# A fused attention and mixture-of-experts kernel: the next batch's normalization and q, k, v projections placed at the end of each softmax-attention batch

## Chip, cores and metric

One core of one Trainium2 chip. The metric is the device time of one execution in microseconds, median of several runs. The hardware profiler took one more execution, from which all rows come. TensorE is called PE, VectorE DVE, ScalarE ACT, GpSimd POOL, and SyncE, which issues most DMAs, SP.

## What is computed

Input x is 4 batches of 512 tokens of 256 features, all float32. Four layers follow each other, each added to x after a layer norm:

```python
x = x + linear_attention(_layernorm(x))      # "attention A", chunks of 64, 16 heads of 16
x = x + moe(_layernorm(x))                   # 2 shared experts, 8 routed ones, top 2
x = x + softmax_attention(_layernorm(x))     # "attention B", below
x = x + moe(_layernorm(x))

# attention B, per batch of t = 512 tokens, H = 16 heads of D = 16
qkv = x @ qkv_w.T + qkv_b
q, k = _rope(q), _rope(k)                    # x * emb, a table of sines and cosines
scores = einsum('bhqd,bhkd->bhqk', q, k) / sqrt(D)
attn = softmax(where(causal, scores, -inf))
out = einsum('bhqk,bhkd->bqhd', attn, v) @ out_w.T + out_b
```

## The kernel before

Batches are worked through one after the other. For each batch the program of each engine is one attention stage and then one shared stage (the layer norm after the attention, the router's logits and ranks, and the two shared experts). After four batches the routed experts of all tokens follow. This happens twice: attention A with batches n = 0 to 3, then attention B with b = 0 to 3 (in the shared stage n = 4 to 7). The change is to attention B and its shared stages. All order is by hand: each engine runs its own written list, and semaphores tie the lists together. PE, DVE, ACT and POOL take their instructions strictly in the order written, so a wait holds everything that is behind it on its engine.

Matmul operands are split into a high and a low part (`fp32r`), and a product takes three passes (`PASSES`, with two feature halves six matmuls). A layer norm is numbered `q`. For one q, in this order: `statistics` (DVE L1045 to L1050, two tokens tiles per half, two halves), `rsqrt_ln` (POOL L650, once for each half), `normalized` (DVE L1059, four token tiles, the first two after the first POOL result), `turned_in` (PE L1578, eight transposes into two PSUM banks), `split_hi` (ACT L787) and `split_lo` (DVE L1066), which write the operand `xt`.

Attention B of batch b, on PE (`attention_b`, L1874): `qk_projected` four times (L1590, 6 matmuls of 512 columns each, for heads' half 0 or 1 and for k or q) and `v_projected` (L1596, four token tiles, 6 matmuls of 256 columns each). DVE takes each q or k out of its bank in `qk_out` (L1435, bias and rope), ACT and DVE split the first half (`half_high` L953, `half_low` L1427) into `ks`, and DMAs of SP and ACT copy rows of `ks` and constant edges into `stack`, four slots of eight heads' rows each (`first_stacked` L554, `rows_stacked` L548, `edges_stacked` L538, ACT's own L996 and L998). The first `stack` slot needs six DMAs, the last two of which wait for `half_low`. Three of the slots lie on the same bytes as `hs`, the hidden layer of the shared stage.

Then a loop over pairs of heads `tau` = 0 to 7, skewed: `scores_by_query` (L1937) gives scores whose row maxima DVE takes (`maxima`, L1448 to L1461); `turned_shifts` (L1917) and `shift_out` (DVE L1440) put the maxima back into the stack; `scores_by_key` (L1992) gives transposed scores, ACT takes exponentials (L971), POOL masks the diagonal blocks (L737), and `products_b` (L2012) multiplies with v, for two values of `tau` at a time. Scores and turned results share a ring of four banks (`ring`, `ORDER`). In the same loop POOL also adds the routed experts' results of the layer before into the x of batch b + 1 (`combined`, L708); `s_cb` counts it.

The end of the batch is one chain: last `products_b`, ACT's `raw_out` (L986), `turned_outputs` (PE L1949), `outputs_out` (DVE L1472, L1477), `turned_half` (PE L1959), `turned_high` (ACT L992), `turned_low` (DVE L1486), `output_projected(1)` (PE L1970), `residual` (DVE L1083 with the shared norm's `statistics` behind each half and `normalized` behind both), the shared stage's `turned_in`. PE fills its waits there with `unread` (L1610), matmuls of 512 columns that nobody reads: 4, 5, 6 and 16 of them.

In the shared stage (`shared`, L1758), PE runs `up(0)`, the turned logits, `up(1)`, `up(2)`, `down(0)`, the next batch's `turned_in`, `down(1)`, `ranks`, `down(2)`; DVE runs beside it the next batch's `statistics` and `normalized`, the routing, `hidden`, `low` (L1347), the next `split_lo`, `ranks_read` and the `residual` of the shared experts, after which it may start the next batch's `half_low`. POOL scatters the routed rows to DRAM (`rows_out`, L662, 8 indirect DMAs) at the start of the next batch.

## Time and profile before

| | us |
|---|---|
| runs | 873.96, 881.14, 872.28; median 873.96 |
| profiled execution, its own time | 878.27 |
| its span, first to last instruction | 876.5 |

The profiled execution's time is its span and 1.8 us around it. A line such as L1970 is a line of the kernel before. "x12" is a number of instructions. A chain row gives the start, the length and the work that the end had to wait for; a timeline row gives what an engine did, with the idle time before it and who ended that in brackets. PEclk is the granted clock of PE as a share of 2.4 GHz.

### The profile page before, as it was taken

What the parts mean: (1) busy time and instruction counts of PE and PEld (TensorE: products, weight loads), DVE (VectorE), ACT (ScalarE), POOL (GpSimd) and SP (SyncE); (2) the same over time, 40 slices, a digit from 0 to 9 for tenths busy, and PEclk for the clock granted to TensorE, in tenths of its full rate; (3) what the DMA queues carried; (4) which work ended last, traced back from release to release, by engine and by line L of the source; (5) the groups of instructions that cost most, each with busy time, mean ns of one, the idle gap of its engine ahead of it and who ended that gap; (6) DMA issues with size and microseconds to landing.
All of it is one profiled execution on the core that took longest, in us unless ns stands there. A gap on an engine that the chain in (4) does not pass through costs nothing.

```text
span 876.5 us, 16827 instructions
## 1 busy us (share of the span) xinstructions
PE 765.7 (87%) x5616; PEld 565.0 (64%) x5616; DVE 568.5 (65%) x1722; ACT 405.2 (46%) x908; POOL 282.4 (32%) x389
## 2 busy tenths in 40 slices
PE   6889899899889999888899898988898988899970
PEld 5768668677667888654457444844475445799860
DVE  5677577676665666468657872877487736555535
ACT  3655446447424555226634552537354532255531
POOL 2110513214242444214513442345225312334432
PEclk9999799999989999989999998999999999899995
DMA  9999303004013333325004510272015201434328
GB/s 274 284 284 291 118 14 98 2 4 143 13 62 91 110 111 110 115 64 178 25 1 127 181 30 1 62 225 53 1 40 139 64 2 35 129 110 122 111 68 286
DMA packets 61451, 91.58 MB, mean 104 GB/s; under 512 B 8120, under 2 KB 46008, under 8 KB 61368
## 3 DMA queue, kind: packets, MB, share of 16 engines
q1 hardware_dynamic: 54168, 71.23, 28.2%
q0 software_dynamic: 6816, 18.75, 6.6%
q8 instruction: 48, 0.79, 0.4%
q10 hardware_dynamic: 384, 0.52, 0.3%
q14 instruction: 35, 0.29, 0.1%
HBM read 36.60 MB, written 41.29 MB: 89 GB/s over the span
## 4 chain that ended last, share of the span: by engine, by line
PE 51%; DVE 11%; ACT 4%; DMA 3%; issue 3%; POOL 0%; SPq 0%; DVEq 0%; ACTq 0%
PE bank L1829 9%; PE bank L1849 7%; PE bank L1590 7%; PE bank L2012 5%; PE bank L1610 4%; PE bank L1937 3%; PE bank L1780 3%; PE bank L1992 2%; PE bank L1839 2%; PE bank L1897 2%; PE bank L1819 2%; DMA yg<-ytd 1%; DMA big<-ks 1%; DVE mx L1450 1%; PE bank L1970 1%
## 5 line engine op out<-in xcount | busy, mean ns | idle before, releaser
L696 POOL DMA_INDIRECT ytd<-ys,ydest x78 | 75.1, 962 | 132.9 <-ACT ys L928 129.8
L1829 PE MATMUL bank<-w_ex,xT 128*128 x468 | 94.7, 337 | 3.6 <-DVE xT L1385 2.0
L662 POOL DMA_INDIRECT xsd<-xf,sidx x64 | 63.6, 994 | 91.0 <-DVE sidx L1164 72.2
L1829 PEld LDWEIGHTS bank<-w_ex,xT 128*128 128x128 f32 x468 | 73.2, 188 | 9.6 <-issue 8.6
L1610 PE MATMUL bank<-ident 128*128 128x512 bf16 x318 | 79.0, 387 | 0.0
L1590 PE MATMUL bank<-xt,w_sg 128*128 128x512 f32 x288 | 74.1, 407 | 4.6 <-ACT xt L787 4.6
L1849 PE MATMUL bank<-w_ex,hT 88*128 x468 | 75.8, 298 | 2.7 <-ACT hT L921 2.2
L1849 PEld LDWEIGHTS bank<-w_ex,hT 88*128 88x128 f32 x468 | 60.4, 189 | 11.5 <-issue 9.9
L1590 PEld LDWEIGHTS bank<-xt,w_sg 128*128 128x128 f32 x288 | 53.1, 192 | 20.3 <-ACT xt L787 5.6
L650 POOL TENSOR_TENSOR rstd<-vl,cst 128x2 f32<-128x2 f32 x32 | 24.3, 759 | 126.7 <-DVE vl L1050 126.7
L1390 DVE TENSOR_TENSOR hT<-bank,hT 88x256 fp32r<-88x256 f32 x78 | 32.8, 421 | 44.7 <-ACT hT L921 44.7
L971 ACT ACTIVATE work<-bank 128x512 f32<-128x512 f32 (+1 forms) x96 | 45.2, 526 | 25.4 <-PE bank L1992 25.4
L1780 PE MATMUL bank<-w_sd,big 128*128 128x256 f32 x288 | 44.0, 310 | 8.0 <-DVE big L1347 8.0
L671 POOL TENSOR_SCALAR_AFFINE_SELECT work<-work 128x512 f32<-128x512 f32 x32 | 20.2, 638 | 93.3 <-ACT work L858 93.3
L1992 PE MATMUL bank<-big 64*128 64x512 f32 (+3 forms) x256 | 42.3, 367 | 8.7 <-ACT qk L971 5.5
L787 ACT CAST xt<-bank 128x512 fp32r<-128x512 f32 x32 | 17.2, 590 | 69.8 <-PE bank L1578 69.2
L936 ACT ACTIVATE work<-bank 128x176 f32<-128x176 f32 x78 | 24.8, 318 | 51.7 <-PE bank L1829 51.5
L1610 PEld LDWEIGHTS bank<-ident 128*128 128x128 bf16 x318 | 28.5, 99 | 31.0 <-issue 3.0
L1411 DVE TENSOR_TENSOR work<-bank,work 128x176 f32<-128x176 f32 x78 | 26.6, 341 | 32.9 <-ACT work L936 32.9
L928 ACT COPY ys<-bank 128x256 f32<-128x256 f32 x78 | 29.1, 373 | 39.7 <-PE bank L1849 39.7
L1897 PE MATMUL bank<-ident,neg 128*128 128x128 bf16 (+1 forms) x192 | 35.6, 243 | 12.5 <-DVE mx L1451 4.5
L1780 PEld LDWEIGHTS bank<-w_sd,big 128*128 128x128 f32 x288 | 40.7, 213 | 9.0 <-DVE big L1347 8.4
(234 smaller groups left out, 1847.2 us busy)
## 6 DMA issues: line engine op xcount, KB each, us to landing
xsd<-rowb SPq DMA_DIRECT2D x3, 5590.0 KB, 46.6
xg<-xsd SPq DMA_DIRECT2D x78, 130.0 KB, 2.2
yg<-ytd SPq DMA_DIRECT2D x5, 1024.0 KB, 6.9
big<-edge SPq DMA_DIRECT2D x32, 128.0 KB, 3.0
big<-xt SPq DMA_DIRECT2D x64, 64.0 KB, 2.1
big<-ks SPq DMA_DIRECT2D x56, 64.0 KB, 2.1
xd<-xb SPq DMA_DIRECT2D x6, 512.0 KB, 3.2
ex_raw<-in_gu_t SPq DMA_DIRECT2D x16, 176.0 KB
```

Source lines behind the costliest of these rows:

```text
L662: pool.indirect_dma_start(xsd, bass.IndirectOffsetOnAxis(sidx[:, n % 2, j, t:t + 1], 0), xf[:, t, :], None).then_inc(l_sc, 16)
L696: pool.indirect_dma_start(ytd, bass.IndirectOffsetOnAxis(ydest[:, j:j + 1], 0), ys[:, j % NYS, :], None).then_inc(l_ys[j % NYS], 16)
L971: nc.scalar.activation(probs_at(tau, a)[:, c:c + n], bank[:, NQB + (tau * NJ + y) % NKB, 0:n], ACT.Exp, scale=DK ** -0.5).then_inc(s_e, 1)
L1390: nc.vector.tensor_tensor(hT[0:IH, j % 2, 1], bank[0:IH, 4 + j % 2, 0:2 * P].rearrange("p (i n) -> p i n", i=2), hT[0:IH, j % 2, 0].bitcas ...
L1590: ins = nc.tensor.matmul(dst, weight(a, k), xt[:, c, k, :], start=(n == 0), stop=(n == 3 * KD - 1))
L1610: nc.tensor.matmul(bank[:, o, :], ident16[:, :], ident16[:, None, :].broadcast_to([P, 4, P]), start=True, stop=True, skip_group_check=True)
L1780: ins = nc.tensor.matmul(bank[:, t // 2, (t % 2) * D:(t % 2 + 1) * D], hs[:, 2 * i + a, t * P:(t + 1) * P], w_sd[:, c, i, :], start=(i == ...
L1829: ins = nc.tensor.matmul(bank[:, 2 + j % 2, 0:2 * I], xT[:, j % 2, a, k, :], w_ex[:, bass.ds(w + (c * KD + k) * 2 * I, 2 * I)], start=(n = ...
L1849: ins = nc.tensor.matmul(bank[:, 6 + j % 2, 0:D], hT[0:IH, j % 2, a, i, :], w_ex[0:IH, bass.ds(w + GU_W + (c * 2 + i) * D, D)], start=(n = ...
L1897: nc.tensor.matmul(bank[:, o, c:c + n * P].rearrange("p (n c) -> p n c", n=n), neg16[:, :], ident16[:, None, :].broadcast_to([P, n, P]), s ...
L1992: ins = nc.tensor.matmul(bank[:, o[a], c:c + L - kb * P], stack[part, tau % NSL, 0, kb * P:(kb + 1) * P], stack[part, tau % NSL, 1, kb * P ...
L2012: ins = nc.tensor.matmul(bank[row:row + 32, 7, kb * P:L], vp[:, kb, 2 * u + odd, 2 * a:2 * a + 2, :], probs_at(odd, place)[:, c0 + c:c0 + ...
```

## The change

For b = 0 to 2 the layer norm, the transposes and the q, k, v projections of batch b + 1 are issued in attention B of batch b, instead of in the shared stage behind it (norm) and at the head of batch b + 1 (projections). The first batch keeps its projections at its head. Between them the edits are:

- POOL runs the norm's two `rsqrt_ln` ahead of the mask (`tau` = 7, `y` = 2), DVE its `statistics`, `normalized` and `split_lo` ahead of the last `outputs` job, PE its `turned_in` behind `products_b(3, 0)`, ACT its `split_hi` ahead of the last `raw_out`.
- PE's `qk_projected` and `v_projected` stand where most `unread` matmuls were; 4 of the 31 stay. DVE's four `qk_out` stand behind the last `outputs` job, behind the last `half` job, between the first half of the `residual` and its statistics (`between`), and behind the second half's statistics and ahead of `normalized` (`behind`).
- The operand of the moved projections lies in `xt2`, the normalized tokens in `xnext` (the bytes of `ks`), the logits in `logits2`; banks are dealt out anew. `tau` = 0 uses the slot that `hs` doesn't cover, so its edge and high rows may be loaded during the shared stage; the three other edges and slots wait for its end as before, and stand behind the whole first slot in SP's list.

The diff, cut to its core (operands renamed, `at_slot` for `tau % NSL` and `ring_bank(k)` for `k % NQB` at each use are left out):

```diff
+QK_BANKS = ((2, 3, 4, 5), (4, 0, 1, 4))
+V_BANKS = ((6, 7), (2, 7))
...
+def ring_bank(k):
+
+    return (k + 2) % NQB
...
-    return 2 * n + 1
+    return 2 * n + 1 if n < B else 2 * n + 2 if n < 2 * B - 1 else 2 * n + 1
...
-    return 2 * B + 2 * b
+    return 2 * B + 2 * b - (b > 0)
...
+def at_slot(tau):
+
+    return (tau + NSL - 1) % NSL
...
         xt = at("xt", [P, 2, KD, L], F32R, at_byte["xt"])
+        xt2 = at("xt2", [P, 2, KD, L], F32R, W + 16384)
+        logits2 = at("logits2", [P, L], F32, W + 16384)[0:32, :]
+        xnext = at("xnext", [P, T, D], F32, at_byte["ks"])
...
+        def logits_of(n):
+
+            return logits2 if B <= n < 2 * B - 1 else logits1
+
+        def turned_to(q):
+
+            return xt2 if q in LATER_B else xt
+
+        def normal_to(q, t):
+
+            return xf[:, t, 0:D] if q in SHARED_LN else xnext[:, t, :] if q in LATER_B else xn[:, t, :]
...
             for b in range(B):
+                if b:
+                    sp.wait_ge(s_k, b * (NT * NJ))
+                else:
+                    sp.wait_ge(s_dn, ST * B)
+                edges_stacked(at_slot(0))
+                first_stacked(b)
                 sp.wait_ge(s_dn, ST * (B + b))
-                for i in range(NSL):
+                for i in range(NSL - 1):
                     edges_stacked(i)
-                first_stacked(b)
                 for tau in range(1, 4):
                     rows_stacked(b, tau)
                 if b < B - 1:
...
                 for tau in range(NT):
                     for y in range(0, NJ, 2):
+                        if b + 1 < B and (tau, y) == (NT - 1, 2):
+                            rsqrt_ln(ln_b(b + 1))
                         pool.wait_ge(s_e, b * (NT * NJ) + tau * NJ + y + 2)
                         for part in diagonal_blocks(tau, y):
...
@@ -767,8 +806,6 @@
             for b in range(B):
                 attention_b(b)
                 rsqrt_ln(ln_s(B + b))
-                if b + 1 < B:
-                    rsqrt_ln(ln_b(b + 1))
...
-                if not last:
+                if not last and n < B:
                     split_hi(ln_s(n) + 1)
...
                     k = RING_AT["half", half]
                     act.wait_ge(s_x, b * NR + k + 1)
-                    nc.scalar.copy(xt[:, 0, half, :], bank[:, k % NQB, :]).then_inc(s_th, 1)
+                    nc.scalar.copy(xt[:, 0, half, :], bank[:, ring_bank(k), :]).then_inc(s_th, 1)
 
                 half_high(0)
                 act.wait_ge(s_bh, 4 * b + 2)
-                nc.scalar.dma_start(*rows_pair(0, *HIGH_ROWS[2])).then_inc(l_st[0], 16)
+                nc.scalar.dma_start(*rows_pair(0, *HIGH_ROWS[2])).then_inc(l_st[at_slot(0)], 16)
                 act.wait_ge(s_bl, 2 * b + 1)
-                nc.scalar.dma_start(*rows_pair(0, *LOW_ROWS[0])).then_inc(l_st[0], 16)
-                v_out(0)
+                nc.scalar.dma_start(*rows_pair(0, *LOW_ROWS[0])).then_inc(l_st[at_slot(0)], 16)
+                if b == 0:
+                    v_out(0, 0)
                 nc.scalar.activation(spare[:, :], cst[:, C_ONE:C_ONE + 1], ACT.Exp)
-                v_out(1)
+                if b == 0:
+                    v_out(0, 1)
                 half_high(1)
...
                         weighted(b + 1, t - 3)
+                if b + 1 < B:
+                    split_hi(ln_b(b + 1))
                 raw_out(NQ - 1)
                 turned_high(1)
+                if b + 1 < B:
+                    for i in range(2):
+                        v_out(b + 1, i)
...
-            def residual(done, first, x, q, before, between=lambda: None):
+            def residual(done, first, x, q, before, between=lambda: None, behind=lambda: None):
 
                 semaphore, count = done
                 for i in range(2):
@@ -1088,6 +1133,7 @@
                     if q is not None:
                         dve.wait_ge(semaphore, count + i + 1)
                         statistics(q, i, x)
+                behind()
                 if q is not None:
                     normalized(q, x)
...
@@ -1332,15 +1378,14 @@
                 b = n % 4
                 last = b == B - 1
                 split_lo(ln_s(n))
-                if not last:
-                    if n < B:
-                        dve.wait_ge(l_x[(b + 1) % 2], 16 * ((b + 1) // 2 + 1))
-                    else:
-                        dve.wait_ge(s_cb, 8 * (b + 2))
+                if not last and n < B:
+                    dve.wait_ge(l_x[(b + 1) % 2], 16 * ((b + 1) // 2 + 1))
                     for h in range(2):
                         statistics(ln_s(n) + 1, h, x_of(b + 1))
                     logits_read(n)
                     normalized(ln_s(n) + 1, x_of(b + 1))
+                elif not last:
+                    logits_read(n)
...
                 low(2)
                 if not last:
-                    split_lo(ln_s(n) + 1)
+                    if n < B:
+                        split_lo(ln_s(n) + 1)
                     routing_rows(n)
                     ranks_read(n)
                 residual((s_rx, 2 * n), 0, x_of(b), None, [(s_dh, n + 1), (s_dn, ST * (n + 1))])
...
-                for op in range(2):
-                    qk_out(0, op)
+                more = b + 1 < B
+                if b == 0:
+                    for op in range(2):
+                        qk_out(0, 0, op)
                 half_low()
-                for op in range(2):
-                    qk_out(1, op)
+                if b == 0:
+                    for op in range(2):
+                        qk_out(0, 1, op)
                 for job in ORDER:
+                    if more and job == ("outputs", NQ - 1):
+                        dve.wait_ge(s_cb, 8 * (b + 2))
+                        for h in range(2):
+                            statistics(ln_b(b + 1), h, x_of(b + 1))
+                        normalized(ln_b(b + 1), x_of(b + 1))
+                        split_lo(ln_b(b + 1))
...
@@ -1504,8 +1559,14 @@
                         turned_low(job[1], src)
                     else:
                         outputs_out(job[1], src)
+                    if more and job == ("outputs", NQ - 1):
+                        qk_out(b + 1, 0, 0)
+                if more:
+                    qk_out(b + 1, 0, 1)
                 dve.wait_ge(s_xb, b + 1)
-                residual((s_rb, 2 * b), 5, x_of(b), ln_s(B + b), [(s_opb, 2 * b + 1), (s_opb, 2 * b + 2)])
+                residual((s_rb, 2 * b), 5, x_of(b), ln_s(B + b), [(s_opb, 2 * b + 1), (s_opb, 2 * b + 2)],
+                         (lambda: qk_out(b + 1, 1, 0)) if more else (lambda: None),
+                         (lambda: qk_out(b + 1, 1, 1)) if more else (lambda: None))
...
-                if not last:
+                if not last and n < B:
                     pe.wait_ge(s_h, ST * n + 2)
                     turned_in(q + 1)
...
-                def qk_projected(half, op):
-
-                    if b and half == 0 and op:
-                        pe.wait_ge(s_rko, B + b)
+                def qk_projected(b, half, op):
+
+                    n = 2 * half + op
+                    if b and n == 3:
+                        pe.wait_ge(s_qb, 4 * b + 1)
                     cols = slice(((2, 0)[op] + half) * P, ((2, 0)[op] + half + 1) * P)
-                    ins = by_feature(bank[:, 2 + 2 * half + op, :], lambda a, k: w_qkv[:, a, k, cols],
-                                     ln_b(b) if half == op == 0 else None)
+                    ins = by_feature(bank[:, QK_BANKS[b > 0][n], :], lambda a, k: w_qkv[:, a, k, cols],
+                                     ln_b(b) if n == 0 else None, xt2 if b else xt)
                     ins.then_inc(s_bp, 1)
...
+                        pe.wait_ge(l_st[at_slot(tau)], st_done(b, tau))
                     if tau == n == 0:
+                        pe.wait_ge(s_rko, B + b)
+                        pe.wait_ge(s_lr, B + b)
+                        pe.wait_ge(s_qb, 4 * b + 2)
+                    if tau == 0 and n == 2:
                         pe.wait_ge(s_rx, 2 * (B + b))
-                        pe.wait_ge(s_qb, 4 * b + 2)
...
-                for op in range(2):
-                    qk_projected(0, op)
-                v_projected(0)
-                for op in range(2):
-                    qk_projected(1, op)
-                v_projected(2)
+                more = b + 1 < B
+                if b == 0:
+                    for op in range(2):
+                        qk_projected(0, 0, op)
+                    v_projected(0, 0)
+                    for op in range(2):
+                        qk_projected(0, 1, op)
+                    v_projected(0, 2)
                 scores_by_query(0, 0)
                 for t in range(NT + 3):
                     odd = t in OUTPUTS_AT
                     r = (t - 3) // 2
                     if t < NT:
                         scores_by_query(t, 2)
-                    if t == 0:
-                        v_projected(3)
+                    if t == b == 0:
+                        v_projected(0, 3)
                     if odd:
                         products_b(r, 2)
                     if t < NT:
@@ -2040,6 +2107,8 @@
                         output_projected(0)
                     if odd:
                         turned_outputs(r)
+                    if t == NT + 1 and more:
+                        qk_projected(b + 1, 0, 0)
                     if t in HALF_DONE:
...
-                    if t == NT:
-                        unread(3, 4)
+                    if t == NT and not more:
+                        unread(1, 4)
                     if t + 1 in OUTPUTS_AT:
                         products_b(r + 1 if odd else (t - 2) // 2, 0)
-                    if t == NT + 1:
-                        unread(3, 5)
-                unread(3, 6)
-                output_projected(1)
-                unread(3, 16)
+                    if t == NT and more:
+                        turned_in(ln_b(b + 1))
+                    if t == NT + 1 and not more:
+                        unread(1, 5)
+                if more:
+                    qk_projected(b + 1, 0, 1)
+                    output_projected(1)
+                    qk_projected(b + 1, 1, 0)
+                    qk_projected(b + 1, 1, 1)
+                    wait_read(("outputs", NQ - 1))
+                    for i in (0, 2, 3):
+                        v_projected(b + 1, i)
+                    unread(3, 4)
+                else:
+                    unread(1, 6)
+                    output_projected(1)
+                    unread(1, 16)
```

## Rows read from the trace of the kernel before

**Rows 1.** Windows: length, busy PE, PEld, DVE, ACT, POOL, PEclk, DMA share, GB/s

```profile
392.24:482.21 89.97, 80.89 (x572) 50.22 (x573) 63.21 (x188) 44.26 (x88) 33.89 (x54) 1.00 0.29 84
482.21:576.60 94.39, 85.23 (x575) 51.36 (x574) 63.37 (x189) 44.28 (x88) 33.92 (x54) 0.95 0.26 79
```

**Rows 2.** Chain, end of batch 0: start us, us, what

```profile
438.49 2.29 PE bank L2012 x32
440.79 1.63 PE bank L1970 x12
...
442.85 1.08 PE bank L1610 x5
443.93 0.55 PE bank L1959 x4
...
446.09 0.96 PE bank L1970 x6
...
452.35 0.67 PE bank L1578 x3
```

**Rows 3.** Chain, from batch 0's shared stage into batch 1

```profile
464.45 0.87 PE bank L1578 x8
...
466.90 1.54 PE bank L1780 x12
468.44 2.76 PE bank L1590 x12
...
473.38 4.02 DMA big<-ks
...
484.09 0.69 DVE big L1440
```

**Rows 4.** Timeline of POOL: start, us, line, operation, [idle before <-releaser]

```profile
435.40 1.41 POOL L708 TENSOR_TENSOR xb<-xb,yg 128x256 f32<-128x256 f32 x2
...
457.31 0.85 POOL L650 TENSOR_TENSOR rstd<-vl,cst 128x2 f32<-128x2 f32 x1 [0.45 <-DVE vl L1050]
```

**Rows 5.** Timeline of DVE

```profile
442.88 0.28 DVE L1472 RECIPROCAL ve<-bank 128x8 f32<-128x8 f32 x2 [8.38 <-PE bank L1949]
...
451.89 0.74 DVE L1059 TENSOR_SCALAR xf<-xb,mv,rstd 128x256 f32<-128x256 f32 x2 [0.27 <-POOL rstd L650]
...
454.87 0.74 DVE L1045 BATCH_NORM_STATS2 st<-xb 128x6 f32<-128x256 f32 x2
...
464.36 0.68 DVE L1347 TENSOR_TENSOR big<-work,big 128x512 fp32r<-128x512 f32 x1
...
471.22 0.75 DVE L1435 SCALAR_TENSOR_TENSOR qk<-bank,vec,cst 128x512 f32<-128x512 f32 x1 [0.61 <-PE bank L1590]
471.89 1.46 DVE L1427 TENSOR_TENSOR ks<-qk,ks 128x512 fp32r<-128x512 f32 x2
```

**Rows 6.** Page, part 6: DMA issues, KB each, median us to landing

```profile
big<-ks SPq DMA_DIRECT2D x56, 64.0 KB, 2.1
```

**Rows 7.** Timeline of SP's DMA issues

```profile
468.47 2.37 SPq L538 DMA_DIRECT2D big<-edge  x4
...
385.32 10.62 SPq L548 DMA_DIRECT2D big<-ks  x15
```

**Rows 8.** Windows of PE: length, busy, PEclk, DMA share, GB/s

```profile
431.07:437.52 6.45, 4.15 (x29) 1.00 0.01 1
...
529.27:535.72 6.45, 6.45 (x42) 0.60 0.00 1
...
468.44:476.03 7.59, 7.59 (x42) 1.00 0.69 192
...
371.60:374.40 2.80, 0.00 (x0) 0.94 0.17 57
374.40:380.90 6.50, 4.50 (x14) 0.50 0.00 0
```

**Rows 9.** Chain, the last products of batch 1

```profile
531.09 3.98 PE bank L2012 x32
```

74 lines of the change are left out of this document (38 added, 36 removed).

## The prediction

> **What bounds the kernel now.** I read the page first, for the busy shares and the chain's shares, then windows of one batch each, then the chain of waits through a batch's end and the next one's head. The windows, cut at the same instruction of every batch, show 89.97 us for the first boundary: PE busy 80.89, DVE 63.21, ACT 44.26 [rows 1]. PE's share says little, because 31 matmuls at the end of each batch of attention B are `unread`. No engine does useful work over a whole batch; what counts are the two stretches where one engine waits for another. The chain of work that ended last shows both.
>
> At the end of a batch the chain goes from the last `products_b` at 438.49 to the output projection's second half at 446.09 and to the shared stage's transposes, whose end is 453.02 [rows 2]. Here PE waits for DVE, ACT and POOL in turn, and its `unread` fill costs at most the us ahead of the products, from the end of the last scores at 437.52 to 438.49.
>
> From the shared stage into the next batch the chain leaves `down(2)` at 468.44, takes two projections (2.76), then `qk_out`, `half_high`, `half_low`, then 4.02 us of DMA into the stack, and reaches the first scores at 477.44; the first `shift_out` starts at 484.09 [rows 3]. From `down(2)` to the scores are 9.0 us, in which PE is busy with projections up to 476.03, 7.59 us long [rows 8]. That is what the change wants back. I take the sum at the boundary of batches 0 and 1 and count it three times.
>
> **What the change costs at the end of a batch.** The moved norm starts when POOL has combined the next batch, at 435.40 + 1.41 = 436.81 [rows 4]. DVE is idle there for 8.38 us, so its statistics cost nothing of its time; that cover is real, since DVE's next instruction starts at 442.88 [rows 5]. But the norm isn't off the path: POOL must do both `rsqrt_ln` ahead of the mask for `y` = 2, and PE must do its transposes ahead of `products_b(3, 2)`. From the first statistics (454.87, [rows 5]) to the end of the second rstd (457.31 + 0.85, [rows 4]) the shared stage needs 3.29 us today. At the new place the second rstd is then ready at 436.8 + 3.3 = 440.1, the last two token tiles 0.74 later, and PE's last transposes about 0.4 after that (452.63 to 453.02 today): 441.25. The three masks left on POOL end at about the same time. Of the 2.29 us of products, the eight matmuls of `y` = 0 are done by then; I count 1.42 for the 24 others (from 2.29 less what eight long ones of 0.11 take): done at 442.67, against 440.79 [rows 2]. The start of the end chain is 1.9 us late. Taking the four `unread` out gives that us back only to `products_b(3, 0)`, which waits again.
>
> The chain from there to `turned_half` took 3.14 us (440.79 to 443.93). The first q or k projection, half of 2.76 = 1.38 us [rows 3], now stands between `turned_outputs` and `turned_half` where 1.08 us of `unread` stood [rows 2]: 0.3 more. So the output projection's second half starts at 446.09 + 2.2 = 448.3.
>
> Then `residual`. Its first add ends 1.75 us later at 450.05. Now DVE, strictly in order, must do `qk_out` for a projection that PE issues behind the whole `output_projected(1)` (1.63): 448.3 + 1.63 + 1.38 = 451.3, and 0.75 for the instruction itself [rows 5] = 452.1. Only then come the statistics of the first half. Without it they would start at 450.05: a new wait of 2.05 us. Behind it on DVE stands everything that the shared stage needs. The rest of the two halves (two statistics of 1.13, as the first one at 454.87 and POOL's second start at 457.31 show, and one add of 0.6) ends at 455.0. The second `qk_out` hides beside POOL's second rstd, but both pairs of `normalized` now stand behind both, where the first pair ran beside POOL before: the tokens end at 457.15, the transposes at 457.5, against 453.02. Sum at the end of the batch: **+4.5 us**, of which 1.9 + 0.3 before the projection and 2.3 behind. PE's own new work (24 + 24 matmuls, done at about 455.6) is hidden by this wait. If DVE were free of it, PE would be the bound there, by some 2.5 us: so the lower bound for this part is about +2.
>
> **What it gives back.** In the shared stage PE loses `turned_in`, 0.87 us [rows 3]. But `down(1)` then waits for `low(1)`, which ends at 465.04 [rows 5] whatever happens before, so of 0.87 only 0.25 to 0.3 is left; `down(2)` ends at 468.15. Bounds 0 and 0.87. DVE loses some 5 us of norm, all beside PE: nothing.
>
> At the head, the two late low DMAs still wait for `half_low`, and this for the shared `residual`, which waits for `down(2)`: 0.1 + one add 0.7 + 1.46 [rows 5] = 2.2 us after `down(2)`, thus 470.4. The DMA took 4.02 us before [rows 3], in a crowd of four edges and 15 row copies on SP's queue. High rows and one edge are now done early, but the scatter on POOL's queue is there still. Bounds 2.1 (the page's median landing of such a copy, [rows 6]) and 4.1; I take 3.0. First scores: 473.4, 4.0 us earlier than before.
>
> Batch 0 loads the slots in another order: three edges (0.59 each, [rows 7]) now stand between the first slot and the rows of `tau` = 1, whose five copies take 0.7 each. In batch 0 these rows were issued by 388.9, now by 390.7, and with 2 us to land they miss their use at 391.8 by about 1.0 us; bounds 0 and 2. At the other boundaries the same issue ends at 476.0 and lands near 478: late only if PE is at full clock.
>
> **The clock.** PE would now wait from 468.15 to 473.4 with nothing to do. The trace has one such gap: no matmul from 371.60, and the clock falls to 0.50 from about 374.4 to 380.9, through 4.5 us of work behind the gap [rows 8]. So I expect the first scores of batches 1 to 3 at 1.2 GHz. Between 477.44 and 484.09 (6.65 us) there is one `v_projected`, now gone, and otherwise PE and DVE in turn. Its six matmuls are a third of the 18 in the head's 7.59 us, of which 24 of 512 columns take 5.52: 0.7. At full clock this would be 5.95; with PE's half doubled for the whole time about 8.6; I take 7.6. `shift_out` then starts at 481.0 against 484.09: **-3.1 us** with the 0.3 of the shared stage in it. Bounds: -1.1 (4.1 of DMA, low clock throughout) and -3.9 (fast DMA, full clock, then held by the rows of `tau` = 1).
>
> The Trainium skill weighs against the change here. Its page "TensorE: Matmul & The Clock Gate", section "Loop structure matters more than you think", says that a long wait for a DMA between matmuls lets TensorE go cold, and that the matmuls behind it run cold. By the one boundary that the trace has, 1.4 us of idle at 476.03, the clock holds and the head would give 3.9; by the rule it gives the 3.1 above or less. The gap at 371.60 agrees with the rule.
>
> At the end of the batch the trace has four cases. Before the last products PE is busy 4.15 of 6.45 us [rows 8], and in the others as much. In batches 0 and 2 the clock held; in batch 1 it was 0.60 over the 6.45 us behind, and the products took 3.98 instead of 2.29 [rows 8, 9]; in batch 3 it fell too. Now the four `unread` go, the products are held in two pieces and PE stands for about 2.5 us more: I expect the fall every time, over work that is dense. Half clock over 3 to 6 us of dense work costs 1.3 to 3.0; I take **+2.2 us**.
>
> **Sum.** 4.5 + 2.2 - 3.1 = +3.6 at a boundary; times 3 = 10.8, and 1.0 in batch 0: **+11.8 us**. The profiled execution (878.27) is 4.3 above the median of 873.96. It has about that in batch 1: 94.39 against 89.97 [rows 1], from two falls of the clock. So I set the sum on the median: 873.96 + 11.8 = 885.8; from the profile it is 878.27 - 4.4 + 11.8 = 885.7.
>
> **Rivals.**
> 1. The clock holds at the end of a batch, as in two of four, and falls only at the head: 4.5 - 3.1 = 1.4 a boundary, 873.96 + 4.2 + 1.0 = 879. For it: the new fill is dense from `products_b(3, 2)` on. Against it: the stretch before is emptier than ever. 0.2.
> 2. It falls at neither: 4.5 - 3.9 = 0.6 a boundary, 877. For it: only the 1.4 us gap. 0.1.
> 3. The clock stays low long at both: 4.5 + 3.0 - 1.1 = 6.4 a boundary, 873.96 + 19.2 + 1.0 = 894. 0.1.
> 4. The other side: the end of the batch doesn't slip, because PE's fill and DVE's `qk_out` both fit into waits that are there anyway. Then a boundary gives the head's 3.9 and costs nothing, and the kernel takes 873.96 - 11.7 + 1.0 = 863, faster. For it: PE is filled with 31 useless matmuls at this place, and DVE idles 8.38 us. Against it: DVE's idle time ends where the chain needs it, and the first `qk_out` in `residual` waits for PE. It decides where the slip at the end falls below the head's gain, thus below 3 to 4 us; the change is faster by over 1% only below about 0.7 us. 0.1.
> The forecast itself has 0.5, with its own range 880 to 891.
>
> **How the numbers follow.** A measurement of this kernel tells about 1% from no change (8.7 us; its runs lie 8.9 apart). Above 882.7 lie four fifths of the forecast's half and rival 3: 0.5. Rivals 1 and 2 and the rest of the forecast are within 1%: 0.4. Rival 4: 0.1. The range goes from 872 to 894: it leaves out rival 4 and half of rival 3, and takes in the bounds of the DMA and the clock.
>
> **What would show it.** In the profile after: from the last `products_b` start to the end of the shared norm's transposes 4 to 8 us more; DVE idle about 1.3 us for PE between L1083's first add and its statistics; PE idle about 5 us behind `down(2)`, ended by the DMA into the stack; PEclk 0.5 in the slice behind; first scores 4 us nearer to `down(2)`; a short DMA wait at `tau` = 1 in batch 0. The forecast is wrong if the shared norm's tokens are less than 3 us late against the last products, or if PE's clock doesn't fall at the head.

## The result, and the profile after

The changed kernel takes 894.36 us in the median of its first four executions (892.11 to 898.4) against 877.43 for the kernel before on the same chip: a ratio of 1.02, interval 1.0145 to 1.0256. Eight more executions, with the kernel before beside them (e11 below), gave 892.93 us and 1.0164 [1.011, 1.0218]. The kernel is slower by some 14 to 17 us where 11.8 were forecast; the first median lies 0.36 us above the range, the second inside it. Ratios and their intervals compare, here and below, the executions within 1.5% of the fastest of their kernel, while medians and mean clocks are over all n, so that for e7, the most scattered kernel, the ratio rests on four of ten.

The first reading is of stretches cut at the same instruction in both profiles, here at the first `shift_out` of each batch. Windows of the changed kernel, first two boundaries, columns as in [rows 1]:

```profile
398.87:494.33 95.46, 80.67 (x546) 49.06 (x544) 63.41 (x188) 44.04 (x88) 34.00 (x54) 0.93 0.29 85
494.33:590.59 96.26, 81.56 (x547) 49.78 (x545) 63.64 (x190) 44.02 (x88) 33.62 (x54) 0.91 0.26 75
```

Against 89.97 and 94.39 us [rows 1], whose cut is another but whose period is the same, DVE, ACT and POOL are busy as long as they were. PE's clock is 0.93 and 0.91 instead of 1.00 and 0.95. No engine got more work; there are new waits, and work done at the low clock. Cut finer (us, from the two profiles; each cell has the changed kernel, then, behind the comma, the kernel before):

| stretch | batch 0 | batch 1 | batch 2 |
|---|---|---|---|
| last `shift_out` to last `raw_out` | 9.19, 7.03 | 10.74, 9.88 | 9.18, 7.03 |
| to `output_projected(1)` | 5.45, 5.24 | 5.65, 5.23 | 5.45, 5.25 |
| to the shared stage's gate projection | 9.85, 7.59 | 9.86, 7.59 | 9.85, 7.58 |
| to the end of `down(2)` | 14.75, 14.75 | 14.75, 14.76 | 14.77, 14.77 |
| to the next batch's first scores | 4.36, 9.01 | 4.29, 9.11 | 4.27, 8.71 |
| to its first `shift_out` | 11.59, 6.65 | 11.32, 6.64 | 11.72, 6.65 |

The end of the batch loses 4.63 us (2.16 + 0.21 + 2.26, batch 0). The first scores come 4.4 to 4.8 us earlier. Then the next stretch loses 4.7 to 5.1 us, and nothing of that gain is left. With 0.96 us in batch 0's head (7.59 instead of 6.63) and what the loops between differ by, the profile is 13.56 us longer from batch 0's first scores to batch 3's first `shift_out`. Of the 17.82 us between the two profiled executions (896.09 and 878.27), 3.80 had come up before attention B begins, in code that the change doesn't touch; over all profiles here this part alone takes 385.9 to 394.9 us. Of the 13.56, 12.78 lie at the three ends of batches, 0.77 between `down(2)` and `shift_out`, 0.96 in batch 0's head and -0.95 in the loops.

Chain of waits of the changed kernel, end of batch 0:

```profile
444.55 0.33 DVE xnext L1103
444.92 1.91 PE bank L1638 x8
446.83 1.43 PE bank L2077 x24
448.26 1.63 PE bank L2035 x12
...
450.32 1.40 PE bank L1651 x6
...
453.78 1.66 PE bank L2035 x12
455.44 2.75 PE bank L1651 x12
458.19 2.87 PE bank L1657 x24
461.06 0.88 PE bank L1671 x4
461.94 1.03 PE bank L1638 x7
```

The chain goes through the moved norm (`xnext`), its transposes at L1638 and only then the 24 held products at L2077, which were one piece of 32 in [rows 2]. Behind the second half of the output projection at 453.78 PE has no gap: q and k, then v, four `unread`, then the shared norm's transposes. Up to the gate projection this is 9.85 us, by the chain all of it PE but for ACT's 0.6; the rows beside e3 below show that DVE sets the pace of the transposes all the same.

Chain of the changed kernel from `down(2)`'s residual into batch 1, to be held against [rows 3]:

```profile
479.14 1.22 DVE ks L1473 x2
480.37 0.47 SPq L586
...
480.88 0.59 SPq L570
...
481.52 0.60 SPq L570
...
482.16 0.60 SPq L570
...
482.81 0.59 SPq L580
...
485.36 3.31 DMA big<-ks
488.67 0.04 issue
488.71 1.46 PE bank L1671 x3
...
491.11 2.67 PE bank L1671 x6
493.79 0.53 PE bank L1979 x4
494.33 0.69 DVE big L1486
```

The DMA that the chain waits for is no longer the one of the first scores. It is that of `tau` = 1: SP issues the last low row (L586), three edges (L570), then five rows (L580), and the last of them lands at 488.67. PE's timeline shows both waits (in brackets at the end of the line), and the instruction behind each:

```profile
482.74 0.29 PE L1959 MATMUL bank<-ident,neg 128*128 128x128 bf16 x2 [4.36 <-DMA big<-ks]
482.95 0.50 PE L2002 MATMUL bank<-big 64*128 64x512 f32 x2
...
484.52 1.46 PE L1671 MATMUL bank<-ident 128*128 128x512 bf16 x3
...
488.71 1.46 PE L1671 MATMUL bank<-ident 128*128 128x512 bf16 x3 [2.01 <-DMA big<-ks]
...
491.04 2.74 PE L1671 MATMUL bank<-ident 128*128 128x512 bf16 x6
```

Windows of PE over the same stretch, columns as in [rows 8]:

```profile
478.40:482.70 4.30, 0.00 (x0) 1.00 0.45 126
482.70:485.70 3.00, 2.96 (x13) 0.64 0.82 253
485.70:488.70 3.00, 1.00 (x5) 0.50 0.90 257
488.70:491.70 3.00, 2.99 (x9) 0.50 0.67 182
```

PE stands 4.30 us, and behind that the granted clock is at 0.50 for 10.2 us: 1.2 GHz. Fill matmuls meant to keep it warm now stand in the path: six behind the wait take 2.74 us, where the same six take 1.47 in batch 0 of this kernel, at full clock. Low stretches between batch 0's first scores and batch 3's end sum to 13.6 us in the kernel before and 47.6 us here.

### The profile page after: what moved, and what is told of

Same layout as the page of the kernel before. It is cut to its first block, busy times and chain, and to the rows that moved or that the text cites. A ratio compares the mean times of both kernels' runs of the same rounds, so it can differ in the third digit from the quotient of the medians.

```text
span 894.3 us, 16663 instructions
## 1 busy us (share of the span) xinstructions
PE 762.9 (85%) x5535; PEld 562.6 (63%) x5535; DVE 569.6 (64%) x1722; ACT 404.4 (45%) x908; POOL 281.3 (31%) x389
## 4 chain that ended last, share of the span: by engine, by line
PE 47%; DVE 11%; DMA 4%; ACT 4%; SPq 4%; issue 3%; POOL 1%; DVEq 0%; ACTq 0%
PE bank L1890 9%; PE bank L1910 7%; PE bank L1651 7%; PE bank L2077 4%; PE bank L1671 3%; PE bank L2002 2%; SPq L580 2%; PE bank L1900 2%; PE bank L1841 2%; PE bank L1880 2%; PE bank L2057 2%; PE bank L1959 1%; PE bank L2035 1%; DMA yg<-ytd 1%; PE bank L1638 1%
## 5 line engine op out<-in xcount | busy, mean ns | idle before, releaser
L1671 PE MATMUL bank<-ident 128*128 128x512 bf16 x237 | 66.5, 421 | 6.9 <-DMA big<-ks 6.9
L687 POOL TENSOR_TENSOR rstd<-vl,cst 128x2 f32<-128x2 f32 x32 | 23.7, 740 | 122.1 <-DVE vl L1094 122.1
L1494 DVE TENSOR_REDUCE mx<-bank 128x1 f32<-128x512 f32 x64 | 41.1, 684 | 22.1 <-PE bank L2002 20.9
L1959 PEld LDWEIGHTS bank<-ident,neg 128*128 128x128 bf16 x192 | 15.9, 100 | 58.1 <-DMA big<-ks 13.8
L776 POOL TENSOR_SCALAR_AFFINE_SELECT work<-work 128x256 f32<-128x256 f32 (+1 forms) x48 | 23.5, 490 | 83.2 <-ACT work L1008 83.2
L2077 PE MATMUL bank<-work,vp 128*32 128x512 f32 (+3 forms) x256 | 47.3, 480 | 0.0
```

The costliest lines, as they stand in the source:

```text
L1494: nc.vector.tensor_reduce(mx[:, n, 3:4], src, AX_X, ALU.max).then_inc(s_xf, 1)
L1671: nc.tensor.matmul(bank[:, o, :], ident16[:, :], ident16[:, None, :].broadcast_to([P, 4, P]), start=True, stop=True, skip_group_check=True)
L1959: nc.tensor.matmul(bank[:, o, c:c + n * P].rearrange("p (n c) -> p n c", n=n), neg16[:, :], ident16[:, None, :].broadcast_to([P, n, P]), s ...
L2077: ins = nc.tensor.matmul(bank[row:row + 32, 7, kb * P:L], vp[:, kb, 2 * u + odd, 2 * a:2 * a + 2, :], probs_at(odd, place)[:, c0 + c:c0 + ...
```

## The experiments

Unless another base is named, each edits the changed kernel. Ratios are to the kernel before, run beside it. The table gathers the results; n counts executions, and the clock is the mean over them. e1 to e4 ran on one chip, e5 to e8 on a second and the rest on a third, so between these groups only ratios compare.

| label | median us (n) | ratio to before [interval] | granted clock |
|---|---|---|---|
| e11_after_again | 892.93 (8) | 1.0164 [1.011, 1.0218] | 0.938 |
| e1_edges | 892.25 (4) | 1.0121 [1.0056, 1.0187] | 0.933 |
| e2_no_unread | 894.68 (4) | 1.0191 [1.0099, 1.0282] | 0.920 |
| e3_behind | 897.64 (4) | 1.0192 [1.0131, 1.0253] | 0.935 |
| e4_fill | 897.64 (4) | 1.0213 [1.0151, 1.0276] | 0.943 |
| e5_edges_fill | 893.85 (4) | 1.0171 [1.0102, 1.0239] | 0.941 |
| e6_norm | 888.92 (4) | 1.0113 [1.0046, 1.0181] | 0.944 |
| e8_norm_only | 884.90 (10) | 1.0092 [1.0052, 1.0133] | 0.944 |
| e7_v_head | 884.54 (10) | 0.9975 [0.9917, 1.0033] | 0.942 |
| e9_loop_fill | 880.90 (12) | 1.0044 [1.0004, 1.0084] | 0.955 |
| e10_wait_fill | 886.17 (12) | 1.0088 [1.0051, 1.0126] | 0.945 |
| e12_both_fill | 880.76 (12) | 0.9997 [0.9951, 1.0042] | 0.957 |
| e13_before_fill | 878.21 (12) | 0.9992 [0.9956, 1.0027] | 0.960 |
| e14_after_fill | 889.35 (6) | 1.0128 [1.0084, 1.0171] | 0.944 |

The kernel before had a clock of 0.958 over 29 executions.

**e1: the rows of `tau` = 1 ahead of the other slots' edges.**

```diff
-                for i in range(NSL - 1):
-                    edges_stacked(i)
                 for tau in range(1, 4):
+                    edges_stacked(at_slot(tau))
                     rows_stacked(b, tau)
```

> The changed kernel with one edit: SP issues the edge of each stack slot just ahead of that slot's rows, instead of all three edges ahead of the rows of tau = 1. Theory Q (the queue): at the head of batches 1 to 3 PE stands 2.0 us at 486.7 for the rows of tau = 1, because two foreign edges (1.2 us of issue, 256 KB) are ahead of them. Then this wait shrinks to under 1 us, the first shift_out comes 1.2 to 2.0 us earlier after down(2) (15.95 us now), batch 0 gains about 1, and the kernel takes 888 to 890 us where the changed one takes 894. Theory C (the clock): the first scores to shift_out take 11.6 us because of PE's low clock and the nine fill matmuls at it, and the DMA wait lies beside them; then the total stays within 1 us of 894.

Its profiled execution (902.51) was the slowest of the four, so only the head is read from it. From first scores to `shift_out` it took 7.77, 8.32 and 8.18 us instead of 11.59, 11.32, 11.72, and 6.63 again in batch 0. PE's timeline of e1:

```profile
490.08 0.28 PE L1958 MATMUL bank<-ident,neg 128*128 128x128 bf16 x2 [4.32 <-DMA big<-ks]
...
494.61 0.82 PE L1670 MATMUL bank<-ident 128*128 128x512 bf16 x3 [0.42 <-DMA big<-ks]
...
495.91 1.47 PE L1670 MATMUL bank<-ident 128*128 128x512 bf16 x6
```

The wait for `tau` = 1 went from 2.01 to 0.42 us, and the clock is back in time for the six fill matmuls. So the order on SP's queue held the head: from `down(2)` to `shift_out` it is 12.09, 12.62 and 12.45 us, where the kernel before has 15.66, 15.75 and 15.37. But 3.4 us at three boundaries would be 10, and the median lies 2 below the changed kernel's (ratio 1.0121, with an interval that overlaps both of the changed kernel's). Where the rest went is clearer in e5.

**e2, e4, e5: fill matmuls against the clock.** e2 takes the fill out where it stands in the path (12 matmuls in every batch but the first: 3, 3 and 6). e4 puts fill into the 4.3 us wait. e5 is e4 with e1's order.

```diff
e2:
-                        scores_by_query(t, 4, 3 if t == 0 else 0)
+                        scores_by_query(t, 4, 3 if t == b == 0 else 0)
...
-                        turned_shifts(t, 6 if t == 0 else 0)
+                        turned_shifts(t, 6 if t == b == 0 else 0)
e4:
                     v_projected(0, 2)
+                else:
+                    unread(5, 20)
                 scores_by_query(0, 0)
```

> The changed kernel without the nine fill matmuls (3, 3 and 6) of tau = 0 in batches 1 to 3; batch 0 keeps them. Theory C: six of them and three of them run at 1.2 GHz behind the DMA wait and take 1.46 + 2.67 us of the chain; without them the first shift_out comes 3 to 4 us earlier at each boundary, 882 to 885 us in all. Theory Q alone: the fill is covered by DVE's maxima and the transfers, as it was in the kernel before; then under 1 us a boundary, 891 to 894.

> The changed kernel with 20 fill matmuls of 512 columns (4.3 us at full clock) into a free bank, issued by PE in batches 1 to 3 ahead of the first scores, where it now stands 4.3 us for the stack's DMA. Theory C: the granted clock stays 1.0 over the head (0.50 to 0.64 now), first scores start at the same time or up to 0.3 later, and first scores to shift_out fall from 11.6 to 8.5 to 9.5 us (what is left over 6.65 is the wait for the rows of tau = 1): 2 to 3 us a boundary, 886 to 888 in all. Theory Q alone: the clock isn't what is late, and the total stays at 893 to 895.

> The changed kernel with both edits at the head of a batch: each slot's edge just ahead of its rows, and 20 fill matmuls in PE's wait for the first slot. If queue order and clock together are what is late at the head, first scores to shift_out fall from 11.3 to 11.7 us (7.8 to 8.3 with the queue's order alone) to 6.6 to 7.2 in every batch, down(2) to shift_out from 15.95 to about 11.2, thus 4.5 us a boundary and 1 in batch 0: 879 to 883 us. If the clock falls later instead (in the loop over tau), the head is as said, but the sum of the kernel is 885 to 890.

e2 shortened the head as much as e1 (7.86, 8.27, 8.33), but its clock then stayed low for 23.9, 20.5 and 23.9 us, far into the loop, and the whole gained nothing. In e4 the first scores ran at full clock. Windows of PE and its timeline:

```profile
480.30:483.00 2.70, 2.65 (x17) 1.00 0.79 260
483.00:486.00 3.00, 0.58 (x4) 0.97 0.87 244
486.00:489.00 3.00, 3.00 (x10) 0.50 0.68 188
```

```profile
485.50 1.17 PE L1671 MATMUL bank<-ident 128*128 128x512 bf16 x3 [2.42 <-DMA big<-ks]
...
487.53 2.30 PE L1671 MATMUL bank<-ident 128*128 128x512 bf16 x6
```

PE reached the wait sooner, waited longer (2.42 us), and the clock fell behind this second wait: the head was 9.98, 11.78 and 10.55 us. With both edits (e5) it was 7.60, 10.77 and 7.68, and the total stayed at 1.0171. In e5's profile the time goes in the loops, first to last `shift_out`: 40.64, 46.54 and 43.23 us for batches 0 to 2, with the clock at 0.50 from 502.0 to 515.7 and from 590.8 to 601.0, where the changed kernel's profile has 40.27, 39.64 and 39.64. But the changed kernel has such falls too in some executions: in e11's profile its loops are 43.92, 43.14 and 39.84 us. So one profile each shows where the time was, and not that the edit sent it there.

**e3: both late `qk_out` behind the residual.** It tests the wait in `residual` that the prediction made the largest part of its 2.3 us.

```diff
-                         (lambda: qk_out(b + 1, 1, 0)) if more else (lambda: None),
-                         (lambda: qk_out(b + 1, 1, 1)) if more else (lambda: None))
+                         (lambda: None),
+                         (lambda: (qk_out(b + 1, 1, 0), qk_out(b + 1, 1, 1))) if more else (lambda: None))
```

> The changed kernel with the qk_out that stood between the first half of the residual and its statistics put behind the second half's statistics, beside the other one. Theory of the prediction: DVE waits 1.35 us there for a projection and then spends 0.75 on it ahead of the shared norm; behind both statistics one of the two hides beside POOL's rstd. First up(0) after output_projected(1) comes about 1.4 us earlier (9.85 us now, 7.59 before), 3 boundaries: 890 us. Rival: PE's own projections (done at 461.06) and the four fill matmuls behind them bound the shared stage's transposes instead; then under 0.5 us a boundary, 893 to 894.

From `output_projected(1)` to the gate projection it is 9.59 us instead of 9.85. First the changed kernel, with DVE's wait, its `normalized` and PE's transposes, then PE's timeline of e3:

```profile
456.87 0.75 DVE L1481 SCALAR_TENSOR_TENSOR qk<-bank,vec,cst 128x512 f32<-128x512 f32 x1 [1.35 <-PE bank L1651]
...
461.20 1.37 DVE L1103 TENSOR_SCALAR xf<-xb,mv,rstd 128x256 f32<-128x256 f32 x4
...
461.78 1.29 PE L1638 MATMUL bank<-cst,xf 128*128 128x128 f32 x8
```

```profile
459.74 1.66 PE L2035 MATMUL bank<-w_out,xt 128*128 128x256 f32 x12 [0.23 <-DVE xt L1532]
461.24 2.91 PE L1651 MATMUL bank<-xt,w_qkv 128*128 128x512 f32 x12
463.99 3.03 PE L1657 MATMUL bank<-w_qkv,xt 128*128 128x256 f32 x24
466.86 1.04 PE L1671 MATMUL bank<-ident 128*128 128x512 bf16 x4
467.73 1.04 PE L1638 MATMUL bank<-cst,xf 128*128 128x128 f32 x8
```

In e3 DVE's tokens are ready when PE comes, and the eight transposes take 1.04 us. In the changed kernel they take 1.29: the last token tile leaves DVE at 462.57, 0.06 us before the transposes of it start. So in the changed kernel DVE ends last, and PE stands right behind it: taking DVE's wait away gives 0.26 us and not the 1.4 expected, and 9.59 us is PE's own bound.

**e8, e6: the moved norm behind the last masks and products.** e8 has only this edit. e6 has e5's too.

```diff
@@ POOL: rsqrt_ln
-                        if b + 1 < B and (tau, y) == (NT - 1, 2):
-                            rsqrt_ln(ln_b(b + 1))
...
                         combined(b + 1, tau - 3)
+                if b + 1 < B:
+                    rsqrt_ln(ln_b(b + 1))
@@ PE: transposes
                     if t == NT + 1:
+                        if more:
+                            turned_in(ln_b(b + 1))
                         output_projected(0)
...
-                    if t == NT and more:
-                        turned_in(ln_b(b + 1))
@@ ACT
                 if b + 1 < B:
+                    raw_out(NQ - 1)
                     split_hi(ln_b(b + 1))
-                raw_out(NQ - 1)
+                else:
+                    raw_out(NQ - 1)
```

> The kernel of e5_edges_fill, with the moved norm placed so that nothing of the last products waits for it: POOL's two rsqrt_ln behind all masks, PE's turned_in behind the last products, ACT's split_hi behind the last raw_out. By the prediction the norm holds the last products by 1.9 us: last shift_out to last raw_out is 9.2 us in the changed kernel, 7.03 before; it falls to 7.0 to 7.5 (8.7 to 9 where the clock falls there), and some 0.9 comes back behind it as transposes ahead of the output projection: 1.0 to 1.3 us a boundary less than e5_edges_fill. If it was the clock and not the norm that held the products, nothing changes.

> The changed kernel with only the norm's placement edited as in e6_norm (POOL's rsqrt_ln behind all masks, PE's turned_in behind the last products, ACT's split_hi behind the last raw_out). Last shift_out to last raw_out 7.0 to 7.5 us where the clock holds (9.2 now), raw_out to output_projected(1) 6.2 to 6.5 (5.45 now): 1.0 to 1.3 us a boundary, 890 to 892 us. If the unread matmuls that went away held the clock there, it falls now and the products take 8.7 or more.

Chain of e8 at the end of batch 0:

```profile
444.99 3.74 PE bank L2079 x32
448.73 1.35 PE bank L1640 x8
450.08 1.43 PE bank L2037 x12
```

The 32 products are one piece again and the transposes stand behind them. Last `shift_out` to `raw_out` fell from 9.19, 10.74 and 9.18 to 7.51, 7.70 and 6.22 us; 0.6 to 1.3 of that came back in the next stretch (6.60, 6.27, 6.72 instead of 5.45, 5.65, 5.45). From the last `shift_out` to the gate projection it is 23.96, 23.82 and 22.79 us (19.86 in batch 0 of the kernel before). Against the changed kernel (24.49, 26.25, 24.48) that is 0.5, 2.4 and 1.7 us less. In batch 0 the clock was low for 3.4 us in both, so 0.5 us is what holding the products costs there net of the transposes behind them; in the other two the changed kernel had 3.4 us more of low clock. The whole came to 884.90 us, faster than the 890 to 892 expected; its ratio of 1.0092 is the lowest of any single edit of the changed kernel, though the intervals overlap. e6 showed the same (7.71, 7.75 and 8.74 us to `raw_out`) and heads of 7.36, 7.11 and 7.28 us.

**e7: v projections and `v_out` at the next batch's head, with e3's and e6's edits.**

```diff
-V_BANKS = ((6, 7), (2, 7))
+V_BANKS = ((6, 7), (6, 7))
...
-                    unread(5, 20)
+                    for i in (0, 2, 3):
+                        v_projected(b, i)
+                    unread(5, 6)
...
-                    for i in (0, 2, 3):
-                        v_projected(b + 1, i)
-                    unread(3, 4)
+                    unread(3, 8)
```

> The kernel of e6_norm, with the three v projections and v_out taken out of the end of the batch and put into PE's wait at the head of the next one (in place of 14 of the 20 fill matmuls; the logits get another place so that xt2 lives on), and both late qk_out behind the residual's statistics. e3_behind left output_projected(1) to up(0) at 9.6 us with PE busy throughout, so by the theory that PE's v projections had become the second bound there, this now falls to 8.6 to 9.0 (7.59 before), with DVE ending it, and the head stays at 11.2 us. 3 us less than e6_norm in all: 872 to 878. If v was covered and DVE alone was the bound, it gives 0 to 0.3 a boundary.

`v_out` moves to the head too, and SP waits for the v projections ahead of a load into their source. The output projection's second half to the gate projection takes 8.54 us at every boundary, 1.3 less than in the changed kernel, and the projections fill the wait for the DMA. By the ratio the kernel is level with the one before (0.9975, interval on both sides of 1), but by the median, 884.54 against 879.06, it isn't quite; its executions go from 870.87 to 893.46, at a mean clock of 0.942. The 872 to 878 expected were not reached.

**e11, and the clock across executions.**

> The changed kernel itself once more, beside the kernel before on the same chip. Its first four executions had a median of 894.4 us at a mean granted clock of 0.936 to 0.944, the kernel before 0.957. Over the repeated executions of one kernel so far, the time falls with the clock by about 7 us for each 0.01. Theory A (the price of the change is mostly waits that drop the clock): the median stays at 891 to 896, ratio to before 1.013 to 1.022, and its executions lie along the same slope, so that at a clock of 0.96 it would take about 879. Theory B (the price is the longer chain, the clock only noise between executions): the same median, but no relation between clock and time among the executions.

The executions of one kernel lie on a line of time against clock. For the kernel before they go from 869.63 us at 0.968 to 889.28 at 0.949, 8.7 us for 0.01 by a fit over 29 (7.2 by one over 19 others); for e11 from 890.52 at 0.94 to 903.16 at 0.931 (and 902.59 at 0.928), 7.5 us for 0.01. The changed kernel never reached more than 0.944. By the second slope the difference in mean clock, 0.020, goes with 15 us, about all of the change's price. That is an association: a wait makes both the time and the fall, and a fall over an idle PE costs nothing. The two profiles show where each lies. The 34 us more of low clock (47.6 against 13.6), at half speed, are 0.019 of the mean clock, about the whole difference, and 30.7 of them lie in the three heads, which are 0.77 us longer together. The 12.78 us are lost at the ends, and 6.8 of these from `output_projected(1)` to the gate projection, where the clock was 1.00 in all three batches. So the slope isn't the price of the clock alone: a good part of the loss is work at full clock. Fill was added where it could tell more.

**e9, e10, e12: fill in the loop, at the waits between batches, and both; on e7.**

```diff
e9:
-                        turned_shifts(t, 6 if t == 0 else 0)
+                        turned_shifts(t, 6 if t == 0 else 2)
e10:
-                    if t == NT and not more:
+                    if t == NT:
                         unread(1, 4)
...
-                    unread(3, 8)
+                    unread(3, 14)
...
-                    unread(5, 6)
+                    unread(5, 12)
e12: e10, and 1 in place of e9's 2
```

> e7 with two fill matmuls (0.22 us each) ahead of the wait for every shift after the first, seven times in each batch, where TensorE waits about 0.3 us in e7. Theory A (falls of the clock inside the loop cost time, and come from its many short waits): fewer falls inside the loop than e7's, mean clock above 0.95, time at or under 880. Theory B (the loop's steps are bound by TensorE as often as by VectorE, so fill is paid for): each step grows by 0.1 to 0.2 us, 3 to 6 us over four batches, and the clock doesn't rise: 886 to 892.

> e7 with more fill at the waits between batches alone: the four fill matmuls ahead of the last products that the change took out are back in every batch, fourteen instead of eight ahead of the shared norm's transposes, twelve instead of six ahead of a batch's first scores. Theory A (what lowers the clock behind a batch's end and head is the idle time there): the low stretches near 439, 534 and 603 us go, mean clock 0.95 to 0.96, time 874 to 880. Theory B (the falls only move, as they did with e1, e2 and e4): mean clock 0.94 to 0.945 as in e7, time 883 to 887.

> e10 and one fill matmul instead of two ahead of each later shift. Theory A: the fewest falls of all the versions, mean clock above 0.955, time 872 to 878, under the kernel before. Theory B: 883 to 889, no better than e7.

Fill in the loop raised the mean clock from 0.942 to 0.955, and the median came down by 3.6 us, though PE does more. No gain in time is shown by that: e7's executions lie 22.6 us apart, and by the ratio it is e9 that is higher (1.0044 against 0.9975, intervals that overlap). Fill at the waits alone hardly changed clock or median (0.945, 886.17); its ratio of 1.0088 is above e7's. Both together gave 0.957 and 880.76: the clock of the kernel before and its time, not the 872 to 878 that theory A wanted. Windows of PE in e12, from `down(2)` through the head:

```profile
477.60:480.60 3.00, 3.00 (x26) 1.00 0.27 84
480.60:482.90 2.30, 2.30 (x12) 1.00 0.78 224
482.90:485.90 3.00, 2.72 (x18) 1.00 0.74 220
485.90:489.50 3.60, 3.20 (x19) 1.00 0.76 231
```

PE is busy for 11.22 of 11.90 us, the clock is full, and `shift_out` starts 11.94 us behind `down(2)` against 15.95 in the changed kernel and 15.66 before. This is the head that the change was after. At the end of its batch 0 the stretch to the gate projection is 23.7 us (8.55 + 6.28 + 8.89) against 19.86 before, so that the 3.7 us gained are spent again. In batch 2, where the clock stayed full, it is 22.08.

**e13, e14: one fill matmul ahead of each later shift, in the kernel before and in the changed kernel alone.**

```diff
-                        turned_shifts(t, 6 if t == 0 else 0)
+                        turned_shifts(t, 6 if t == 0 else 1)
```

> The kernel before with one fill matmul ahead of the wait for every shift after the first, seven in a batch, as in e12. Theory A (what the fill in the loop gave in e9 and e12 was a deficit of the clock that the change had made by its waits; the kernel before hasn't got it): no gain, 877 to 883, clock 0.955 to 0.962. Theory B (the loop's short waits cost clock in any version, the kernel before too, so that e9 and e12 reached parity by something that isn't the change's): clock above 0.965, 868 to 874.

> The changed kernel with the same seven fill matmuls in a batch and nothing else. Theory A (the falls inside the loop follow from the cold or idle head): the head isn't mended, so it stays at 10 to 12 us from first scores to the first shift, and the whole at 888 to 894. Theory B (the loop's own waits make the falls): clock 0.95, 882 to 887, with the head's 16 us from down(2) to the first shift unchanged.

The kernel before gains nothing (0.9992). The changed kernel comes to 889.35 us, in the range of theory A, with a head of 10.42, 9.36 (below its 10) and 10.57 us. Its first two boundaries, windows:

```profile
398.55:494.69 96.14, 83.07 (x553) 50.27 (x551) 63.66 (x189) 44.05 (x88) 33.93 (x54) 0.91 0.27 81
494.69:587.13 92.44, 79.70 (x554) 49.41 (x552) 63.63 (x189) 44.04 (x88) 33.63 (x54) 0.94 0.26 78
```

So the fill in the loop shows no gain in the kernel before. In the changed kernel the median is 3.6 us lower (892.93 to 889.35, clock 0.938 to 0.944), with intervals of the ratio that overlap: a gain is likely and not shown. Whether the falls in the loop follow from the emptier boundaries stays open: the changed kernel's first profile has none in any loop, e11's has three (at 412.8, 498.1 and 709.8), the first of them in batch 0, ahead of any changed boundary. No run shows what sets off a single fall in a loop.

## Why the prediction was wrong

**Start of the chain at the end of a batch, +1.9 and +0.3: right.** Measured 2.16 and 0.21 in batch 0. In e8, with the norm out of the way, the products end 1.67 us earlier at the same 3.4 us of low clock, and 1.15 of that goes to the transposes behind them: most of this term would be paid wherever the transposes stand.

**Behind the output projection, +2.3: right.** It measured 2.26. DVE's wait for `qk_out` is there, 1.35 us, and DVE ends last. With the wait gone (e3) PE's new matmuls bound the stretch at 9.59 us, 2.00 more than the kernel before, which is the lower bound of "about +2" that the prediction gave for this case. The 1.4 us that I expected of e3 were against this: with the two bounds 0.3 us apart, freeing DVE can give no more. e7, which takes v away too, gives 1.3.

**Shared stage, -0.3: missed.** It gained 0.00: 14.75 us before and after. `down(1)` waits 0.66 us for `low(1)`, as foreseen, and this ended as late as before.

**DMA of the late low row, 3.0 us out of 2.1 to 4.1: on the long side.** First scores came 4.3 us behind `down(2)` instead of 5.25; the low end of the bounds was the better value.

**The head, -3.1: the step that failed.** It measured +0.29, -0.14 and +0.63 us from `down(2)` to `shift_out`. The prediction had seen the three edges on SP's queue ahead of the rows of `tau` = 1, and priced them in batch 0 (+1.0; measured 0.96). For the other batches it said "late only if PE is at full clock", and the 7.6 us from first scores to `shift_out` hold nothing for the wait. The rows came about when foreseen: the fifth issue ended 7.66 us behind `down(2)` (7.85 foreseen) and the copy landed at 488.67, 10.29 behind it (9.85 foreseen). But PE, with the clock low for most of the way, needed only 3.96 us from its first scores to this point (482.74 to 486.70), and even from the 5.25 foreseen for the first scores that makes 9.2, ahead of the landing. Coming 0.9 us earlier than that, it stood 2.01 us. Then the clock's price was taken as 1.65 us (7.6 against 5.95); here the low stretch lasted 10.2 us, over three and then six fill matmuls behind the second wait (1.46 and 2.67 us of the chain). I had used the two causes as alternatives, a held row or a low clock. They come together: PE stands, runs at 1.2 GHz, and stands again at `tau` = 1. e1 removes the first cause and 3.4 us with it, on average. e2 takes the fill from behind the waits, and 3.0 to 3.7 us with it. e4 keeps the clock up over the first scores alone, and gains 1.6, -0.5 and 1.2. e12 removes both causes, and its heads are 6.63, 6.68 and 6.12 us.

The Trainium skill, "TensorE: Matmul & The Clock Gate", section "Loop structure matters more than you think", has a long DMA wait between matmuls turn the matmuls behind it cold. Here the trace agrees, 4.30 us of nothing and 0.50 behind it, at all three boundaries.

**The clock at the end of a batch, +2.2: too big.** The fall came at every boundary, as said (442.6, 538.2, 633.8), for 3.4, 6.8 and 3.4 us. But at two of three it cost some 0.3 us over the 1.9 of the norm (2.16 - 1.9), because it was over at 446.0, while PE's transposes waited for the last token tile, which left DVE at 446.33; the dense work came behind. In batch 1, where the kernel before had its own fall, the stretch grew by 0.86 only.

**Sum.** The forecast boundary was 4.5 + 2.2 - 3.1 = 3.6 us. The measured one is 4.9 at the first (4.63 + 0.29), with the loops between going from -1.5 to +0.6: 12.6 us for three, and 0.96 in batch 0, make the 13.56. The forecast of 11.8 is near this by two errors of opposite sign, 6.7 us at the end where the mean of the three is 4.3, and -3.1 at the head where it is +0.3. Rival 3 (894) hit the time by luck, and not by its terms: the clock wasn't low long at the end, and the head's bound of -1.1 was passed. Rival 4 is out: the end slipped by 4.63, 3.54 and 4.61 us, and the head gained nothing to set against it.

**The base.** The forecast stood on a median of 873.96 from three executions; with a fourth it was 877.43, and 879.05 over 29 others. So 3.5 of the 8.6 us between 885.8 and 894.36 are the base, 1.8 are the sum as the profile shows it (13.56 for 11.8), and 3.4 are what the medians differ by beyond the profile's 13.56, which no row places. On 877.43 the forecast would have been 889.2, inside the range as e11's 892.93 is.

What the prediction wanted to see came: the shared norm 5.6 us later against the last products, 1.35 us of DVE's wait, 4.36 of PE's, the clock at 0.50 behind it, first scores 4.65 us nearer to `down(2)`, 0.88 us of wait at `tau` = 1 in batch 0. The same wait in batches 1 to 3, which turned the head's sign, wasn't on its list.

## What to carry to other kernels

Work moved ahead to shorten one wait uncovers the next transfer in the same queue: list the queue from its first item to the second and third consumer, and price each against the engine's new, earlier arrival. Where an engine's clock falls behind an idle stretch, put work into the gap ahead of it. Fill behind the gap only trades: six matmuls there took 2.74 us instead of 1.47, and without them the low stretch was 20.5 to 23.9 us long instead of 10.2 (e2). Where two engines bound a stretch within 0.3 us, moving the work of one gives at most that much. And a head that is mended (11.94 us in e12, 12.09 already with the queue's order alone in e1) doesn't make the kernel faster while the end of the batch has lost as much.

## What the runs showed of the hardware

- Between executions of one kernel, time and granted clock went together: 8.7 us for 0.01 in the kernel before, 869.63 at 0.968 to 889.28 at 0.949. The changed kernel's mean clock lies 0.020 lower; how much of its 14 to 17 us is owed to that, no run shows.
- Fill matmuls of 0.22 us in the loop's short waits raised the mean clock from 0.942 to 0.955 (e7 to e9); one in place of two left it at 0.960 against 0.959 in the kernel before (e13).
- Taking fill away behind a cold start left the clock low for 20.5 to 23.9 us (e2), with it 10.2 us: there the fill in the path cost at one place what it spared at another.
